# Sorted-attention and expert layer on eight cores: input in four parts on two queues, masks earlier, bucket sums in two steps

### What is the reference?

```python
xn = layernorm(x)                                   # x: (4, 2048, 256)
q, k, v = heads(xn @ w_q), *heads(split(xn @ w_kv)) # 16 heads of 64, 64 buckets of 32 tokens
# 4 local heads: each bucket attends to itself and both neighbours, no bucket beyond the ends
local = softmax(where(outside, neg, bq @ look_around(bk).T)) @ look_around(bv)
# 12 sorted heads: bucket sums -> a soft order of buckets
R = softmax(relu(concat(bq.sum(2), bk.sum(2)) @ sort_w))
k2, v2 = concat(R @ bk, bk), concat(R @ bv, bv)
sink = softmax(bq @ k2.T * 64 ** -0.5) @ v2
attn = merge(local, sink) @ w_out + b_out
# 64 experts, the best 8 of each token, and 2 shared ones, on the same xn
p = softmax(xn @ router_w + router_b); tw, ti = top_k(p, 8); tw /= tw.sum()
ffn = sum_e cw[e] * (silu(xn @ w1[e] + b1[e]) @ w2[e] + b2[e]) + shared(xn)
out = x + attn + ffn
```

### What was edited?

The eight own tiles of the input are loaded as four parts of two, two issued by SyncE and two by ScalarE, from an input laid out by partition; the first pair's weights go to SyncE's queue, the constants to ScalarE's. The warm-up multiplies a tile of ones that VectorE sets, and waits for no transfer. ScalarE takes a square root of a constant before its first step. The first weight split is wholly on GpSimd. `prepare` is cut in two: `masks` stands early, the rest late. `sums` runs as two steps, and the four maxima stand ahead of the inverses.

```diff
-X_PARTS = (range(0, 2), range(2, 4), range(4, 8), range(8, 12), range(12, 16))
-OWN_PARTS = 3
+X_PARTS = (range(0, 2), range(2, 4), range(4, 6), range(6, 8), range(8, 12), range(12, 16))
+OWN_PARTS = 4
...
-    s = [("stats", 0), ("norm", 0), ("splitw", 0), ("stats", 1), ("norm", 1), ("stats", 2), ("warm", 0), ("xt", 0), ("warm", 1), ("xt", 1), ("norm", 2), ("warm", 2),
-         ("kv", 0, 0, 0), ("xt", 2), ("xt", 3), ("stats", 3), ("q", 0, 0), ("kv", 0, 1, 0), ("norm", 3), ("kv", 0, 0, 1),
-         ("q", 0, 1), ("xt", 4), ("kv", 0, 1, 1), ("prepare",), ("halo", 0), ("splitw", 1), ("splitwo", 0), ("seed",), ("sums",)]
+    s = [("stats", 0), ("norm", 0), ("stats", 1), ("norm", 1), ("splitw", 0), ("warm", 0), ("xt", 0), ("warm", 1), ("stats", 2), ("xt", 1), ("norm", 2),
+         ("warm", 2), ("kv", 0, 0, 0), ("xt", 2), ("stats", 3), ("norm", 3), ("q", 0, 0), ("xt", 3), ("stats", 4), ("kv", 0, 1, 0), ("norm", 4),
+         ("masks",), ("kv", 0, 0, 1), ("q", 0, 1), ("xt", 4), ("kv", 0, 1, 1), ("halo", 0), ("sums", 0), ("splitw", 1), ("splitwo", 0)]
...
-    s += [("max", 0, 1), ("kv", 1, 0, 0), ("exp", 0, 1), ("max", 0, 2), ("kv", 1, 0, 1), ("inv", 0, 1), ("mul", 0, 1), ("exp", 0, 2),
-          ("max", 0, 0), ("q", 1, 0), ("inv", 0, 2), ("mul", 0, 2), ("exp", 0, 0), ("q", 1, 1), ("max", 0, 3), ("inv", 0, 0),
-          ("mul", 0, 0), ("exp", 0, 3), ("kv", 1, 1, 0), ("pt", 0, 1), ("inv", 0, 3), ("mul", 0, 3), ("kv", 1, 1, 1), ("splitwo", 1),
-          ("pt", 0, 2), ("halo", 1), ("pv", 0, 1), ("pt", 0, 0), ("pv", 0, 2), ("logits", 0), ("pt", 0, 3), ("stats", 4),
+    s += [("seed",), ("max", 0, 1), ("exp", 0, 1), ("max", 0, 2), ("exp", 0, 2), ("kv", 1, 0, 0), ("max", 0, 0), ("exp", 0, 0), ("kv", 1, 0, 1),
+          ("max", 0, 3), ("exp", 0, 3), ("inv", 0, 1), ("mul", 0, 1), ("q", 1, 0), ("inv", 0, 2), ("mul", 0, 2), ("sums", 1), ("q", 1, 1), ("inv", 0, 0),
+          ("mul", 0, 0), ("inv", 0, 3), ("mul", 0, 3), ("kv", 1, 1, 0), ("pt", 0, 1), ("kv", 1, 1, 1), ("splitwo", 1), ("pt", 0, 2), ("halo", 1), ("pv", 0, 1),
+          ("pt", 0, 0), ("pv", 0, 2), ("prepare",), ("pt", 0, 3), ("stats", 5),
...
-WARM_UPS, WARM_BANK = (6, 4, 6), 3
+WARM_UPS, WARM_BANK = (8, 3, 3), 3
...
-                    pe.matmul(ps[:, WARM_BANK, 0:P], ident, ident, start=True, stop=True)
+                    pe.matmul(ps[:, WARM_BANK, 0:P], still[:], still[:], start=True, stop=True)
...
+            load_x(sp, 0)
+            sp.dma_start(wst[:, 0, :], a["pair_w"][0]).then_inc(w_in[0], 16)
+            load_x(sp, 3)
+            load_x(sp, 4)
+            load_x(sp, 5)
...
+            load_x(act, 1)
             act.dma_start(ident, a["consts"][:, 0:P]).then_inc(ident_in, 16)
-            act.dma_start(wst[:, 0, :], a["pair_w"][0]).then_inc(w_in[0], 16)
+            load_x(act, 2)
+            act.dma_start(consts[:, P:], a["consts"][:, P:]).then_inc(consts_in, 16)
+            act.wait_ge(eps_ready, 1)
+            nc.scalar.activation(first_std[:], eps[:], ACT.Sqrt)
...
-            def prepare():
+            def masks():
                 dve.wait_ge(consts_in, 16)
                 dve.wait_ge(ident_in, 16)
                 nc.vector.tensor_copy(identr[:], ident)
                 nc.vector.tensor_copy(lmask[:, 0, :], raw_mask[:, 0, :])
                 nc.vector.tensor_copy(lmask[:, 1:5, :], raw_mask[:, 1:2, :].to_broadcast([P, 4, P]))
-                nc.vector.tensor_copy(lmask[:, 5, :], raw_mask[:, 2, :])
+                nc.vector.tensor_copy(lmask[:, 5, :], raw_mask[:, 2, :]).then_inc(masks_ready, 1)
+            def prepare():
                 nc.vector.tensor_copy(rw[:, :, 0], raw_rw)
...
-                    pe.wait_ge(consts_ready, 1)
+                    pe.wait_ge(masks_ready, 1)
```

More of the change, by code:

```diff
@@ L217, in program @@
         eps = sb("eps", [P, 1])
+        first_std = sb("first_std", [P, 1])
+        still = sb("still", [P, P])
         std = sb("std", [P, TILES])
@@ L296, in program @@
         consts_ready = sem("consts_ready")
+        masks_ready = sem("masks_ready")
+        warm_ready = sem("warm_ready")
         q_zeroed = sem("q_zeroed")
@@ L426, in moves_of, with load_x @@
             return moves
+        def load_x(eng, k):
+            n = slice(X_PARTS[k].start, X_PARTS[k].stop)
+            to = xb[:, n] if k < OWN_PARTS else others[:, n.start - OWN_TILES:n.stop - OWN_TILES]
+            eng.dma_start(to, a["x"][:, n]).then_inc(x_in[k], 16)
         block = ctx.enter_context(nc.Block())
@@ L431, in _ @@
         def _(sp):
[L432 to L435, removed]
             def regroup(i):
@@ L514, in split_columns @@
             def split_columns(p, cols, hi, lo):
-                if hi is not w_hi or p > 0:
-                    nc.gpsimd.tensor_copy(wh[:, p % 2, cols], wst[:, p % 2, cols]).then_inc(hi, 1)
+                nc.gpsimd.tensor_copy(wh[:, p % 2, cols], wst[:, p % 2, cols]).then_inc(hi, 1)
                 pool.wait_ge(hi, p + 1)
@@ L568, in xt @@
             def xt(t2):
+                if t2 == 0:
+                    pe.wait_ge(ident_in, 16)
                 wait_free("xt", t2)
@@ L801, in turn_outputs @@
                 full(last, "rows", t, r)
-            pe.wait_ge(ident_in, 16)
+            pe.wait_ge(warm_ready, 1)
             does = dict(
@@ L816, in norm @@
             def norm(k):
-                if k == 0:
-                    act.wait_ge(eps_ready, 1)
                 act.wait_ge(ln_step, LN_STEPS * k + 2)
@@ L828, in norm @@
                                          ).then_inc(norm_odd, 1)
[L830 to L834, removed]
             def xt(t2):
@@ L960, in finish @@
                                          ).then_inc(yt_ready[t], 1)
+            load_x(act, 1)
             act.dma_start(ident, a["consts"][:, 0:P]).then_inc(ident_in, 16)
-            act.dma_start(wst[:, 0, :], a["pair_w"][0]).then_inc(w_in[0], 16)
-            does = dict(norm=norm, splitw=splitw, xt=xt, kv=keys_values, q=queries, halo=halo, v2=v2_rows, exp=exp,
+            load_x(act, 2)
+            act.dma_start(consts[:, P:], a["consts"][:, P:]).then_inc(consts_in, 16)
+            act.wait_ge(eps_ready, 1)
+            nc.scalar.activation(first_std[:], eps[:], ACT.Sqrt)
+            does = dict(norm=norm, xt=xt, kv=keys_values, q=queries, halo=halo, v2=v2_rows, exp=exp,
                         pt=turn_probs, pv=outputs, gate=gate_exps, mix=mix, sorted=sorted_kv, logits=logits, weigh=weigh, w=w, h=silu, g=hidden_high, fin=finish)
@@ L1038, in prepare, with sums @@
                 nc.vector.tensor_tensor(b2l[:], raw_b2, b2h[:].bitcast(F32), ALU.subtract).then_inc(consts_ready, 1)
-            def sums():
+            def sums(i):
                 for n in range(4):
                     wait_evicted(dve, "xt", n)
[L1044 to L1048, removed]
+                tile, to = ((xh, xs), (xl, xs_lo))[i]
+                nc.vector.tensor_reduce(to[:], tile[:].bitcast(F32).rearrange("p c (u t) -> p c u t", t=W), AX.X, ALU.add
+                                        ).then_inc(sums_step, 1)
+                if i == 1:
+                    dve.wait_ge(sums_step, 2)
+                    nc.vector.tensor_tensor(xs[:], xs[:], xs_lo[:], ALU.add).then_inc(sums_step, 1)
             def less_max(p, n):
@@ L1203, in _ @@
             nc.vector.memset(eps[:], LN_EPS).then_inc(eps_ready, 1)
+            nc.vector.memset(still[:], 1.0).then_inc(warm_ready, 1)
             for s in range(2):
@@ L1207, in _ @@
             nc.vector.memset(gate[:], 0.0).then_inc(sort_zeroed, 1)
-            does = dict(stats=statistics, norm=norm, xt=xt, prepare=prepare, sums=sums, max=less_max, inv=inverse_sum, pv=outputs,
+            does = dict(stats=statistics, norm=norm, xt=xt, masks=masks, prepare=prepare, sums=sums, max=less_max, inv=inverse_sum, pv=outputs,
                         op=add_out, feat=features, logit=sort_logits, gate=gates, rt=turn_gate, mix=mix,
@@ L1215, in _ @@
                     does[step[0]](*step[1:])
-INPUTS = dict(x=(T, D), consts=(P, C_ALL), pair_w=(PAIRS, P, PAIR_W), sort=(len(SINKS), P, 2 * BUCKETS), block_w=(BLOCKS, P, BLOCK_W))
+INPUTS = dict(x=(P, TILES, D), consts=(P, C_ALL), pair_w=(PAIRS, P, PAIR_W), sort=(len(SINKS), P, 2 * BUCKETS), block_w=(BLOCKS, P, BLOCK_W))
 def build_program():
@@ L1282 @@
         maps.append({
-            "in_x": np.ascontiguousarray(x[b].reshape(BUCKETS, W, D)[order].reshape(T, D)),
+            "in_x": np.ascontiguousarray(x[b].reshape(BUCKETS, W, D)[order].reshape(TILES, P, D).transpose(1, 0, 2)),
             "in_consts": np.ascontiguousarray(np.concatenate([np.eye(P, dtype=np.float32), window_masks(half), *fixed], axis=1)),
```

### Where does the old version spend its time?

The page is one execution under the profiler, slowest core; times in us unless marked ns, Lnnn a source line. Parts: engine busy times, 40 slices in busy tenths (PEclk is TensorE's granted clock), DMA queues, the critical chain, the costliest instruction groups (busy, mean ns, idle before and its releaser), DMA issues.

```text
span 522.6 us, 10988 instructions; the slowest of 8 cores (521.3 to 522.6 us)
## 1 busy us (share of the span) xinstructions
PE 498.1 (95%) x3554; PEld 423.3 (81%) x3554; DVE 360.5 (69%) x645; ACT 283.7 (54%) x512; POOL 112.0 (21%) x102
## 2 busy tenths in 40 slices
PE   4959989999999999999999999999999999999995
PEld 4757878979989899899898888888777777777784
DVE  4595677786867867858576232677777777777774
ACT  3616546456575564564758646554545545454552
POOL 4241415003040040220105011211221121122100
PEclk9969999999999999999999999999999999999999
DMA  8540060100101001200002011111111112111002
GB/s 238 136 84 0 15 75 2 47 2 4 45 2 48 2 1 47 82 1 3 1 3 82 21 31 52 40 57 47 40 43 59 41 41 56 46 41 41 0 2 80
DMA packets 14374, 21.66 MB, mean 41 GB/s; under 512 B 2800, under 2 KB 8048, under 8 KB 14320
## 3 DMA queue, kind: packets, MB, share of 16 engines
q1 hardware_dynamic: 14032, 20.38, 14.9%
q10 hardware_dynamic: 288, 0.59, 0.5%
HBM read 17.82 MB, written 1.05 MB: 36 GB/s over the span
## 4 chain that ended last, share of the span: by engine, by line
PE 60%; DVE 21%; issue 8%; ACT 7%; DMA 1%; DVEq 1%; ACTq 0%; POOL 0%; SPq 0%; POOLq 0%
PE ps L556 13%; PE ps L558 12%; PE ps L557 12%; PE ps L620 9%; DVE shared L1182 8%; DVE shared L1173 4%; PE ps L696 4%; ACT shared L941 3%; ACT mixed_h L932 2%; PE ps L648 2%; PE ps L673 2%; DVE wl L1188 2%; DMA xb<-in_x 1%; PE ps L681 1%; DVE pr L1056 1%
## 5 line engine op out<-in xcount | busy, mean ns | idle before, releaser
L952 ACT ACTIVATE wh<-shared 128x512 fp32r<-128x512 f32 x80 | 50.6, 633 | 96.5 <-DVE shared L1182 87.1
L1188 DVE TENSOR_TENSOR wl<-shared,wh 128x512 fp32r<-128x512 f32 x80 | 54.7, 683 | 61.4 <-ACT wh L952 61.4
L541 POOL TENSOR_TENSOR mixed_l<-work,mixed_h 128x512 fp32r<-128x512 f32 x40 | 51.9, 1299 | 186.3 <-ACT mixed_h L932 186.3
L1182 DVE TENSOR_TENSOR shared<-shared 128x512 f32<-128x512 f32 x64 | 60.2, 941 | 14.8 <-ACT shared L941 14.6
L556 PE MATMUL ps<-wh,mixed_h 128*128 128x512 f32 x160 | 64.5, 403 | 1.8 <-DVE wl L1188 1.5
L556 PE MATMUL ps<-xh,mixed_h 128*128 128x512 f32 x160 | 62.8, 393 | 0.0
L558 PE MATMUL ps<-wh,mixed_l 128*128 128x512 f32 x160 | 62.5, 391 | 0.0
L557 PE MATMUL ps<-wl,mixed_h 128*128 128x512 f32 x160 | 62.3, 390 | 0.0
L558 PE MATMUL ps<-xh,mixed_l 128*128 128x512 f32 x160 | 62.3, 390 | 0.0
L557 PE MATMUL ps<-xl,mixed_h 128*128 128x512 f32 x160 | 62.3, 389 | 0.0
L941 ACT ACTIVATE shared<-ps,consts 128x512 f32<-128x512 f32 x80 | 54.0, 675 | 11.3 <-PE ps L558 10.8
(11 more groups left out here) (152 smaller groups left out, 981.6 us busy)
## 6 DMA issues: line engine op xcount, KB each, us to landing
work<-in_block_w SPq DMA_DIRECT2D x40, 256.0 KB, 2.6
wst<-in_pair_w SPq DMA_DIRECT2D x7, 512.0 KB, 3.8
others<-in_x SPq DMA_DIRECT2D x2, 512.0 KB, 12.8
rows_x<-shared SPq DMA_DIRECT2D x8, 128.0 KB
rows_x<-others SPq DMA_DIRECT2D x8, 128.0 KB
out<-acc SPq DMA_DIRECT2D x4, 256.0 KB, 2.4
consts<-in_consts SPq DMA_DIRECT2D x1, 566.0 KB, 10.1
xb<-in_x SPq DMA_DIRECT2D x2, 256.0 KB, 5.5
```

The lines of the kernel that those rows point to most:

```text
L541: nc.gpsimd.tensor_tensor(ffn_l[:, k % SLOTS, :], stage[:, k % SLOTS, :], ffn_h[:, k % SLOTS, :].bitcast(F32), ALU.subtract).then_inc(bloc ...
L952: nc.scalar.activation(gh[:, n % 2, :], hid[:, n % 2, :], ACT.Copy).then_inc(g_hi, 1)
L1182: nc.vector.tensor_tensor(src, src, cwb[:, r % 2, t * FT:(t + 1) * FT], ALU.mult).then_inc(hid_scaled, 1)
L1188: nc.vector.tensor_tensor(gw[:, n % 2, :], hid[:, n % 2, :], gh[:, n % 2, :].bitcast(F32), ALU.subtract).then_inc(g_ready, 1)
```

### What were the times without the change?

| | before |
|---|---|
| profiled execution | 524.3 us |
| span of its slowest core | 522.6 us |
| TensorE busy | 498.1 us (95%) |
| VectorE busy | 360.5 us (69%) |
| ScalarE busy | 283.7 us (54%) |
| GpSimd busy | 112.0 us (21%) |
| TensorE idle, in 0 to 40 us | 14.1 us |
| chain that ended last | TensorE 60%, VectorE 21%, issue 8%, ScalarE 7% |

### What happened to the run time?

The kernel now needs 0.94% less time.

The changed kernel takes 520.16 us (519.54 to 521.07 in four runs) beside 525.56 us before: a ratio of 0.9906, 95% interval 0.9892 to 0.992. That is 5.4 us less, where 12.2 were forecast. One execution of the kernel before, at 579.97 us, fell in a slow state of the chip and is left out of the ratio. The cores were all near 522 us before (521.3 to 522.6); now their spans reach from 515.0 to 519.5 us.

What follows compares the result with a forecast made beforehand. TensorE has almost no idle time from about 40 us, so only the first 40 us can gain: 4.1 (start) + 5.65 (mask wait) + 2.5 (clock) = 12.2 us from 525.1, predicting 513.0 us, range 509.0 to 518.5.

Steps and rivals of the forecast that it cites:

- the start: Up to the first projection, at 15.42 us before: forecast at about 11.3 us, 4.1 us less.
- the second part: Second part of the input, statistics at 9.39 us before: expected at about 5 us with two parts issued on two queues.
- The table load: 1.28 us load in the first part's chain: the root's table was to load while the input is on its way.
- The weights: First projection's weights: landed near 7.6 us, their split on GpSimd one step longer but ended before the projection.
- a projection at 11.3: First projection on TensorE: expected at about 11.3 us after statistics, transposes and eviction, 4.1 us less.
- The mask wait: Local scores waiting for the last of the constants: with the masks earlier, the 5.65 us go.
- 2.5 for the clock: Four score groups at halved clock, 8.4 us against about 1.5 each at full clock: some 2.5 us back.
- The late order of sums and softmax: Four maxima at a stretch, after the scores: nothing taken off, as five projections precede the first turned probabilities.
- The way to a slower time that the prediction named: Shorter warm-ups halve the clock through six projections, 8.3 us more; with VectorE contention and late weight split, 528; slower: 0.03.

### Why was the prediction wrong?

**The main cause.** The change holds two halves that work against each other. Early masks and the new order of sums and softmax are worth 11.5 us: with the start of the old kernel put back and all the rest of the change kept, the kernel took 513.6 us instead of 525.1. The new start costs 6.1 us of this, as the whole change brings only 5.4 (6.6 us from median to median, 520.2 and 513.6). Nearly all of it lies between the first projection and the first mask product, which are 18.24 us apart with the new start and 12.18 with the old one, in the mean of the cores.

**The failed steps.** The prediction expected the start to be 4.1 us shorter, and nothing of that came. And it took the new list of steps to cost nothing between the first projection and the mask product, where it costs 6.1 us; its sum had no term for this.

**Where those 6.1 us go.** The largest piece is a wait that the new list of steps made. Cutting the third input part into two gave the fourth part statistics of its own, and the list puts them behind the eviction of the third part's transposes. VectorE takes its steps in order, so it idled 2.4 to 4.0 us for that eviction, whose transposes stand behind the first projection on TensorE; then statistics, normalization and transposes of the fourth part followed one another while TensorE paused for 3.02 to 3.15 us on every core. What the order costs without any half clock is seen on the one core of the changed kernel that ran every product at full speed:

```profile
15.37 0.47 PE L559 MATMUL ps<-xh,wh 128*128 128x512 f32 x1 [0.97 <-DVE xl L1000]
...
22.00 0.72 PE L579 MATMUL ps<-consts,shared 128*128 128x128 f32 x4 [3.15 <-ACT shared L830]
...
31.61 0.48 PE L665 MATMUL ps<-lmask,identr 128*128 128x512 f32 x1
```

There it is 16.24 us from the first projection to the mask product, 4.1 more than the 12.18 of the old start: the pause, and shorter waits behind it. (Three cores without half speed in the run with more warming took 16.2 as well.) The other 2.0 us of the mean are half speed on the other cores, the 1.2 GHz level of the granted clock (0.51 from 25 to 30 us on the slowest core). Of 85 products at half speed on the eight cores 56 stand behind the pause and 29 ahead of it. With the pause filled by products of no use and twice as many of these at the start, none was left behind the pause and the way to the mask product was 1.3 us shorter. The remaining 0.7 us are the first projections; why they run at half speed on some cores is not shown. With the fourth part's statistics put two steps forward and nothing else changed, the pause and the half speed behind it were gone, a shorter wait of 1.05 us came up, the way was 3.5 us shorter, and the kernel took 517.1 us, 3.1 less.

**The start, forecast 4.1 us shorter, is as long as before.** The first projection began at 15.57 us in the mean of the cores and begins at 15.40. The prediction expected that with two queues the second part would be there, and its statistics would run, at about 5 us; they begin at 8.96 in the mean, as before (9.04). From there to the projection it is 6.4 us, as the forecast had it (6.3), so only this beginning was wrong. Two things hold it up. The second part's statistics stand behind the first part's normalization in VectorE's list, 2.3 to 2.9 us after the first part's statistics, and begin right after it on all eight cores without a wait for a transfer. And with two parts issued at once the first part's statistics moved from 4.94 to 6.54 us: with the old queues put back in the changed kernel they came at 4.2 to 5.0 us on six cores (7.0 and 7.9 on two), but then the second part's came at 7.6 to 10.7, and the time was 521.5 us. Neither arrangement shortens the start. The Trainium skill, "DMA: Bandwidth & Descriptors", section "Issuing engines are not separate DMA queues", says that transfers issued by several engines run on the same 16 transfer engines and interleave, so that only the time to issue them is saved. The trace agrees: 1.6 us later for the first part. The table load did leave the chain, as forecast: it runs at 3.1 to 3.6 us, and from the first part's statistics to the projection it is 8.5 to 9.5 us where it was 10.1 to 11.6. That gain and the later first part cancel. The weights were forecast for 7.6 us; their split began at 8.3 to 9.5 and ended at 11.1 to 12.3, so it would have held up a projection at 11.3 on most cores.

**The mask wait, forecast 5.65 us and 2.5 for the clock, was right.** With the masks moved alone the kernel before took 517.0 us, 8.5 less; the mask product came 5.7 us earlier, the granted clock behind it was 1.00, and the four score groups took 2.2 us less in the mean of the cores, and 2.6 on the slowest core of the kernel before.

**The late order of sums and softmax was worth more than the nothing that was forecast.** From the first mask product to the first product of the experts it is 245.3 us with the masks alone and 241.7 with the new order, and the kernel goes from 8.5 to 11.5 us below the kernel before. The maxima of the softmax start 4.0 us sooner after the mask product, as the second bucket sum and an addition that GpSimd held up no longer stand ahead of them, and waits of TensorE for VectorE go (0.61, 0.66, 1.25 and 0.39 us on one core). Sums in two steps, maxima together and late constants were not timed one by one. So the sum of 12.2 us lands near the 11.5 of the kernel with the old start, but by luck: 4.1 us that did not come stand against 3.4 that were not counted (3.0 of this order, 0.4 of the masks). Less the 6.1 us of the new start, that is the 5.4 us measured.

**The way to a slower time that the prediction named**, a clock halved through the projections, did happen in part. It was put down to shorter warm-ups and priced at 8.3 us for all six projections; it came mostly behind the pause and cost some 2.0 us in the mean. More warming at the start and in the pause took 0.6 us off the time, which is within the spread of the runs.

### What carries over to other kernels?

Where a load is cut into smaller parts, each part brings its own statistics, normalization and transposes into every engine's list, and one of them that stands behind an eviction turns a step off the path into a round trip through three engines: follow each new part through the list of each engine, and ask at every step what it waits for that is not its own data. A change of several parts is best timed in halves; here one half was worth 11.5 us and the other cost 6.1.

An earlier transfer is worth only what the engines behind it let through: here an earlier second part alone could win nothing, as its statistics had to wait for the first part's normalization, 2.3 to 2.9 us after the first part's statistics.

### What was not expected of the hardware?

A long GpSimd instruction can hold up a short VectorE instruction until it ends. The constants' copy that took 4.53 us beside GpSimd's residual sum takes 0.22 in the changed kernel (at 54.96 us); with the masks moved alone an addition of 0.23 us took 2.90 beside that sum; and at the start the two-column shift of 0.16 us took 0.71 to 1.63 on the eight cores of the changed kernel, beside the weight split. A reduction of the bucket sums beside the residual sum kept its 2.28 us. The Trainium skill, "SBUF — State Buffer", section "Who interferes with whom", says that a VectorE instruction with two inputs in SBUF, or a copy in a mode with two ports, contends with GpSimd for a port pair that the one that comes first holds for its whole instruction, and that reductions do not. The addition and the residual sum agree: the sum began first, at 29.83 us, and they end 0.08 us apart (34.47 and 34.39).

The record of the granted clock and the lengths of the products can differ early in a run: on the slowest core of the changed kernel the windows from 10 to 20 us say 1.00, while products took 0.63 us there from 15.98 us on. Up to 20 us the lengths of equal products were the safer sign in these traces.
